# A newly arranged order of parts in one period of a software-pipelined graph network kernel

## The chip, the core and the metric

The kernel runs on one core of a Trainium2 chip. Such a core has a matrix engine (TensorE, PE in the profile, with its weight loads shown as PEld), a vector engine (VectorE, DVE), an engine for activation functions and copies (ScalarE, ACT), a general engine (GpSimd, POOL) and an engine that issues DMA transfers here (SyncE, SP). Each works through its own list of instructions in the order in which the program gives them, and semaphores make one engine wait for another. Matmul results land in eight banks of a small memory called PSUM, from which the other engines read them. The metric is the device time of one execution in microseconds.

## The reference, cut to what matters

Sixteen graphs of 512 nodes with 256 features go through four layers of graph networks, each with a normalization before it and a residual sum after it.

```python
h = relu(layernorm(x));  x = x + L0(h, adj)   # transition = adj*exp(leaky_relu(si+sj)), row-normalized; two hops
h = relu(layernorm(x));  x = x + L1(h, adj)   # A = exp(leaky(8*tanh((s_i+s_j)/8)))*adj, normalized; A @ h @ w
h = relu(layernorm(x));  x = x + L2(h, adj, adj)  # 8-head attention, scores times 2*adj, softmax, output product
h = relu(layernorm(x));  x = x + L3(h, adj)   # relu([h, adj @ h / deg] @ W.T)
```

## The kernel before, in words

One graph (batch `g`, 0 to 15) is one item of a pipeline. Its work is cut into 528 named parts, such as `turn:26` (TensorE transposes softmax tile 26 of 32). A part is the work of one engine and signals one semaphore of its name. The string `ORDER` (line 35 on) lists the parts of one period, each as name, index and lag. `build_sequence` (line 99) runs through the string 19 times; in run `t` a part with lag `l` works on batch `t - l`. So several batches are under way in one period: in the kernel before, layer 0 and 1 of a batch have lag 1, attention and layer 3 lag 2, and some of the last sums lag 3. Every engine's program filters its own parts out of this one sequence. The order of the string is therefore the order of instructions on each engine, and the waits are written beside each part, by name, so that they hold for any order. The PSUM banks are handed out in rotation along the sequence by `hand_out_banks` (line 149): a part that takes a bank waits for the reader of the bank's previous content.

The parts that matter below, in the order in which one batch meets them:

- Layer 0: `stats0`, `var0` (VectorE), `rstd0` (GpSimd), `norm0` (VectorE), `turn_h0` (TensorE transposes), `high0` (ScalarE, ReLU copy), `low0` (VectorE), the products `g_c` and `g_ab`, the hops `hop1` and `hop2`, and the sums `x1`. The layers 1, 2 and 3 begin with the same chain under their own digit.
- Layer 1: the product `y` (TensorE), `y_copy` (ScalarE), the row `s1` (TensorE, waits for `y_copy:3`), `s1_copy`, then on ScalarE per row block `t_tanh`, `t_pre` (Prelu), `t_exp`; `alpha1` (VectorE), `a_high1` (ScalarE), `a_low1` (VectorE); the aggregation `agg1` (TensorE), `inv2`, `scale2`, `x2` (VectorE).
- Attention: the products `qk` and `v`, `q_out`, `k_out`, `v_out` (ScalarE), `q_low`, `k_low` (VectorE), and 32 tiles: `score` (TensorE, four tiles each), `mask` (VectorE), `negate` (GpSimd), `exp` (ScalarE), `inverse` (VectorE), `scale` (GpSimd), `turn` (TensorE), `p_copy` (ScalarE). Eight tiles make a `weight` product (TensorE), `ctx` copies it (ScalarE), and `out2` (TensorE, two per batch) is the output product, summed up in `x_out2` (VectorE).
- Layer 3: the product `z` (TensorE), `z_copy` (ScalarE), the aggregation `adj3` (TensorE), `mix3` and `x3` (VectorE), then `store`.

In the trace, line 381 is `product3` (`y`, `z`, `qk`, `v`, `g_ab`, `g_c`), 401 `adj3`, 413, 419 and 420 the aggregations `hop1`, `hop2`, `agg1`, 428 `si` and `s1`, 440 the `turn_h` transposes, 499 `score`, 506 `turn`, 517 `weight`, 528 `out2`. On ScalarE 615 and 616 are `y_copy`, 620 `s1_copy`, 625 `t_tanh`, 629 `t_pre`, 632 `t_exp`, 605 `a_high`, 659 `exp`, 671 `p_copy`, 679 `ctx`.

On SP, `load_adj` waits until the batch two before has used its buffer (`mask`, `turn_adj`, `deg`), `load_x` until `x2:3` of the batch before is done.

Of the kernel before, what the change touches and what calls it, by code (L numbers as in the profile page):

```python
# [36 lines left out]
    stats0:1:1 var0:1:1 qk:0:2 stats0:2:1 stats0:3:1 x3:1:3 var0:2:1 rstd0:1:1 var0:3:1 deg:0:1 qk:1:2
    adj_copy:2:1 x3:2:3 rstd0:2:1 qk:2:2 q_out:0:2 mix3:3:3 norm0:0:1 norm0:1:1 norm0:2:1 q_low:0:2 turn_adj:3:1
    k_out:0:2 rstd0:3:1 k_low:0:2 norm0:3:1 turn_h0:0:1 score:0:2 turn_h0:1:1 turn_h0:2:1 q_out:1:2 deg:1:1
    q_low:1:2 mask:0:2 adj_copy:3:1 mask:1:2 x_bias:0:2 turn_h0:3:1 high0:0:1 negate:0:2 v:0:2 negate:1:2  # L40
    high0:1:1 low0:0:1 low0:1:1 exp:0:2 mask:2:2 v:1:2 negate:2:2 mask:3:2 inverse:0:2 v_out:0:2 score:1:2
    exp:1:2 negate:3:2 scale:0:2 v_out:1:2 g_c:0:1 exp:2:2 mask:4:2 qk:3:2 inverse:1:2 exp:3:2 negate:4:2
    mask:5:2 negate:5:2 exp:4:2 inverse:2:2 exp:5:2 turn:0:2 k_out:1:2 mask:6:2 g_c:1:1 g_bias:0:1 p_copy:0:2
    mask:7:2 inverse:3:2 scale:1:2 negate:6:2 scale:2:2 turn:1:2 inverse:4:2 score:2:2 k_low:1:2 scale:3:2
    turn:2:2 g_bias:1:1 mask:8:2 mask:9:2 g_c:2:1 negate:7:2 g_c:3:1 g_bias:2:1 g_bias:3:1 p_copy:1:2 exp:6:2
    turn:3:2 scale:4:2 inverse:5:2 negate:8:2 p_copy:2:2 mask:10:2 mask:11:2 exp:7:2 negate:9:2 exp:8:2
    scale:5:2 si:0:1 turn:4:2 inverse:6:2 scale:6:2 deg:2:1 exp:9:2 p_copy:3:2 inverse:7:2 score:3:2 scale:7:2
    mask:12:2 si_copy:0:1 p_copy:4:2 e_pre:0:1 g_ab:0:1 turn:5:2 e_pre:1:1 e_exp:0:1 turn:6:2 alpha0:0:1
    e_exp:1:1 inverse:8:2 g_copy:0:1 e_pre:2:1 alpha0:1:1 g_ab:1:1 a_high0:0:1 p_copy:5:2 e_pre:3:1 inverse:9:2
    negate:10:2 g_low:0:1 g_ab:2:1 mask:13:2 turn:7:2 a_low0:0:1 p_copy:6:2 e_exp:2:1 scale:8:2 g_copy:1:1  # L50
    mask:14:2 e_exp:3:1 mask:15:2 alpha0:2:1 g_copy:2:1 g_ab:3:1 negate:11:2 a_high0:1:1 negate:12:2 p_copy:7:2
    a_high0:2:1 negate:13:2 turn:8:2 negate:14:2 g_low:1:1 x_bias:1:2 alpha0:3:1 g_low:2:1 score:4:2 negate:15:2
    a_high0:3:1 g_copy:3:1 a_low0:1:1 scale:9:2 exp:10:2 a_low0:2:1 a_low0:3:1 g_low:3:1 inverse:10:2 exp:11:2
    p_copy:8:2 exp:12:2 scale:10:2 turn:9:2 inverse:11:2 mask:16:2 weight:0:2 mask:17:2 scale:11:2 p_copy:9:2
    exp:13:2 negate:16:2 negate:17:2 inverse:12:2 hop1:0:1 turn:10:2 hop1:1:1 mask:18:2 inverse:13:2 exp:14:2
    deg:3:1 ctx:0:2 exp:15:2 scale:12:2 turn:11:2 hop1:2:1 sum1:0:1 mask:19:2 inverse:14:2 scale:13:2 inv1:0:1
    sum1:1:1 inverse:15:2 mix1:0:1 turn:12:2 turn:13:2 inv1:1:1 exp:16:2 negate:18:2 exp:17:2 scale:14:2
    turn:14:2 hop1:3:1 inverse:16:2 scale:15:2 sum1:2:1 inverse:17:2 u_high:0:1 p_copy:10:2 u_low:0:1 inv1:2:1
    mix1:1:1 mix1:2:1 sum1:3:1 p_copy:11:2 inv1:3:1 p_copy:12:2 p_copy:13:2 p_copy:14:2 turn:15:2 score:5:2
    p_copy:15:2 u_high:1:1 scale:16:2 mix1:3:1 mask:20:2 turn:16:2 u_low:1:1 exp:18:2 mask:21:2 scale:17:2  # L60
    p_copy:16:2 mask:22:2 inverse:18:2 negate:19:2 negate:20:2 u_high:2:1 u_high:3:1 scale:18:2 turn:17:2
    mask:23:2 p_copy:17:2 u_low:2:1 exp:19:2 u_low:3:1 negate:21:2 exp:20:2 inverse:19:2 negate:22:2 x_bias:2:2
    weight:1:2 scale:19:2 score:6:2 negate:23:2 exp:21:2 turn:18:2 mask:24:2 mask:25:2 inverse:20:2 x_bias:3:2
    hop2:0:1 inverse:21:2 mix2:0:1 ctx:1:2 turn:19:2 hop2:1:1 exp:22:2 mask:26:2 negate:24:2 scale:20:2
    scale:21:2 negate:25:2 inverse:22:2 scale:22:2 exp:23:2 p_copy:18:2 p_copy:19:2 x1:0:1 turn:20:2 stats1:0:1
# [938 lines left out]
```

How the kernel before makes its waits and increments, by code:

```python
        @block.sync  # L303
# [28 lines left out]
                        (bias_o[:, :], rows(bo, D)),  # L332
                        (bias_qk[:, 0, :], bq.rearrange("(c p) -> p c", p=P)),
                        (bias_qk[:, 1, :], bk.rearrange("(c p) -> p c", p=P)),
                        (raw_bv, bv.rearrange("(c p) -> p c", p=P)),
                    ):
                        sp.dma_start(dst, src).then_inc(s_raw_late, 16)
            for name, i, g in SEQUENCE:
                par = g % 2
                if name == "load_x":
                    sp.wait_ge(done["x2"], at("x2", NT - 1, g - 1))
                    sp.dma_start(x_raw[:, :, :], x_v[g]).then_inc(s_x_in, 16)
                    if g == 0:
                        weights()
                elif name == "load_adj":
                    sp.wait_ge(done["mask"], at("mask", TILES - 1, g - 2))
                    sp.wait_ge(done["turn_adj"], at("turn_adj", NT - 1, g - 2))
                    sp.wait_ge(done["deg"], at("deg", NT - 1, g - 2))
                    sp.dma_start(adj[par][:, :, :], adj_v[g]).then_inc(s_adj_in[par], 16)
                elif name == "store":
                    sp.wait_ge(done["x3"], at("x3", NT - 1, g))
                    sp.dma_start(out_v[g], x[par][:, :, :]).then_inc(s_stored[par], 16)
            for par in range(2):
                sp.wait_ge(s_stored[par], 16 * B // 2)
# [339 lines left out]
        @block.gpsimd  # L695
        def _(pool):
            pool.memset(ident[:, :], 0.0).then_inc(s_clear, 1)
            pool.wait_ge(s_clear, 1)
```

## Time and profile before

| what | value |
|---|---|
| time, median of 3 runs | 1632.78 us (1632.65 to 1634.37) |
| the profiled execution | 1633.13 us, span of its trace 1631.3 us |
| TensorE matmuls busy | 1507.4 us, 92% |
| VectorE busy | 1263.0 us, 77% |
| ScalarE busy | 1189.2 us, 73% |
| GpSimd busy | 727.8 us, 45% |
| DMA engines | 7.3% of their span |
| chain that ended last | TensorE 83%, ScalarE 8%, VectorE 5% |

The profile is one execution. A busy share is a mean over stages in which different engines end last, so the rows below are taken stage by stage. A row of the view in order of time gives the start of an instruction or of a merged group, its length, engine, source line, operation, what it writes and reads, its shape and count, and in square brackets the idle time ahead of it with the engine and line that ended the wait. The records of matmuls overlap a little, so the start of the next row says better than a length what a part costs.

### The profile page before, as it was taken

The numbers are of one execution on the slowest core, as the hardware profiler recorded it, in microseconds if no ns is written. First come the engines' busy times: TensorE is split into PE (matmuls) and PEld (weight loads), VectorE is DVE, ScalarE is ACT, GpSimd is POOL, SyncE is SP. The second block draws the span as 40 slices with busy tenths as digits, with TensorE's granted clock in tenths as the row PEclk, the third lists the DMA queues.
The fourth block names the chain that finished last, engine by engine and source line by source line (L and its number), as shares of the span: only waits on it lengthen the run. The fifth ranks groups of instructions, "written<-read, shape, count | busy, mean of one in ns | idle before, by whom it ended". The sixth has DMA issues, their size and how long they took to land.

```text
span 1631.3 us, 34788 instructions
## 1 busy us (share of the span) xinstructions
PE 1507.4 (92%) x11932; PEld 1259.6 (77%) x11932; DVE 1263.0 (77%) x3973; ACT 1189.2 (73%) x2765; POOL 727.8 (45%) x1607
## 2 busy tenths in 40 slices
...
DMA packets 30205, 39.71 MB, mean 24 GB/s; under 512 B 2000, under 2 KB 21456, under 8 KB 30032
## 3 DMA queue, kind: packets, MB, share of 16 engines
...
## 4 chain that ended last, share of the span: by engine, by line
PE 83%; ACT 8%; DVE 5%; issue 2%; DMA 1%; SPq 0%; POOL 0%; POOLq 0%; ACTq 0%; DVEq 0%
PE bank L381 26%; PE bank L506 13%; PE bank L517 7%; PE bank L401 7%; PE bank L499 6%; PE bank L413 6%; PE bank L420 6%; PE bank L419 6%; PE bank L528 3%; PE bank L440 3%; ACT alpha L625 2%; PE bank L460 2%; ACT scores L659 1%; DVE alpha L813 1%; DVE scores L895 1%
## 5 line engine op out<-in xcount | busy, mean ns | idle before, releaser
L729 POOL TENSOR_SCALAR scores<-scores,inverse 128x512 f32<-128x512 f32 x512 | 368.6, 726 | 150.6 <-DVE inverse L900 150.5
L895 DVE CUSTOM_DVE_ANT_0 scores<-bank,adj 128x512 f32<-128x512 f32 x512 | 339.0, 684 | 59.6 <-PE bank L499 36.4
L659 ACT ACTIVATE scores<-scores,minus_peak 128x512 f32<-128x512 f32 x512 | 376.2, 752 | 3.7 <-POOL minus_peak L724 1.7
L671 ACT COPY probs_t<-bank 128x512 f32<-128x512 f32 x512 | 285.8, 614 | 33.1 <-PE bank L506 33.1
L506 PE MATMUL bank<-ident,scores 128*128 128x128 f32 x2048 | 286.5, 275 | 6.7 <-POOL scores L729 3.5
L710 POOL TENSOR_SCALAR var_eps<-mean_var 128x1 f32<-128x1 f32 x256 | 62.2, 243 | 504.9 <-DVE mean_var L772 501.1
L506 PEld LDWEIGHTS bank<-ident,scores 128*128 128x128 f32 x2048 | 230.9, 140 | 56.9 <-issue 22.5
L575 ACT ACTIVATE ht<-bank 128x512 fp32r<-128x512 f32 x128 | 69.2, 592 | 190.8 <-PE bank L440 190.8
L724 POOL TENSOR_SCALAR minus_peak<-peak 128x1 f32<-128x1 f32 x512 | 113.3, 225 | 205.0 <-DVE peak L895 202.3
L381 PE MATMUL bank<-wg,ht 128*128 128x258 f32 (+1 forms) x768 | 163.0, 356 | 12.1 <-DVE dmax L949 11.6
L714 POOL TENSOR_TENSOR rstd<-var_eps,minus_half 128x1 f32<-128x1 f32 x256 | 152.6, 596 | 21.3
L381 PEld LDWEIGHTS bank<-wg,ht 128*128 128x128 f32 x768 | 121.0, 195 | 37.1 <-DVE dmax L949 11.9
L381 PE MATMUL bank<-w3t,ht 128*128 128x512 f32 x384 | 123.6, 493 | 24.5 <-ACT ht L575 24.5
L381 PEld LDWEIGHTS bank<-w3t,ht 128*128 128x128 f32 x384 | 94.4, 251 | 50.5 <-issue 27.8
L419 PE MATMUL bank<-value_low,alpha_high 128*128 128x256 f32 x512 | 129.9, 285 | 0.0
L420 PE MATMUL bank<-value_high,alpha_low 128*128 128x258 f32 x512 | 129.6, 285 | 0.0
L499 PE MATMUL bank<-k,q 32*128 32x512 f32 x1536 | 124.4, 424 | 5.1 <-DVE peak L895 4.7
L792 DVE SCALAR_TENSOR_TENSOR ht<-bank,ht 128x512 fp32r<-128x512 f32 x128 | 83.6, 685 | 55.2 <-ACT ht L575 54.9
L517 PE MATMUL bank<-probs_t,v 128*32 128x256 f32 x2048 | 123.8, 382 | 1.0 <-ACT probs_t L671 0.9
L401 PE MATMUL bank<-z,adj_t 128*128 128x256 f32 x512 | 115.6, 379 | 0.0
L659 ACT ACTIVATION_READ_ACCUMULATOR scores<-scores,minus_peak 128x1 f32 x512 | 113.4, 221 | 0.0
L900 DVE RECIPROCAL inverse<-sums 128x1 f32<-128x1 f32 x512 | 76.7, 156 | 40.5 <-ACT scores L659 39.3
...
## 6 DMA issues: line engine op xcount, KB each, us to landing
...
x_raw<-in_x_dram SPq DMA_DIRECT2D x16, 512.0 KB, 3.8
out_dram<-x SPq DMA_DIRECT2D x16, 512.0 KB, 3.3
...
probs_t<-in_L_gnn_W_dram SPq DMA_DIRECT2D x1, 512.0 KB, 6.9
...
```

The lines of the kernel that those rows point to most:

```text
L381: last = pe.matmul(to, left(a, c), right(b, c), start=(n == 0 and c == 0), stop=(n == 2 and c == DC - 1))
L401: last = pe.matmul(to, weights[:, j, i * P:(i + 1) * P], values[:, j, :], start=(j == 0), stop=(j == NT - 1))
L419: pe.matmul(to[:, 0:D], alpha_high[:, j, i * P:(i + 1) * P], low[:, j, 0:D], start=False, stop=False)
L420: last = pe.matmul(to[:, 0:width], alpha_low[:, j, i * P:(i + 1) * P], high[:, j, :], start=False, stop=(j == NT - 1))
L499: last = pe.matmul(to[head][:, :], q[a][mine, c, r * P:(r + 1) * P], k[b][mine, c, :], start=(n == 0), stop=(n == 2))
L506: last = pe.transpose(to[:, c * P:(c + 1) * P], scores[:, i % RING, c * P:(c + 1) * P], ident[:, :])
L517: last = pe.matmul(to[head * HD:(head + 1) * HD, 0:2 * P], v[:, c, lo:lo + HD], probs_t[:, i % 2, head, c, :], start=(c == 0), stop=(c == ...
L659: act.activation(scores[:, s, :], scores[:, s, :], ACT.Exp, bias=minus_peak[:, s:s + 1], accum_out=sums[:, s:s + 1]).then_inc(done["exp"], 1)
L671: act.copy(probs_t[:, unit % 2, head, :, half * P:(half + 1) * P], bank[b][:, :].rearrange("p (c n) -> p c n", n=P)).then_inc(done["p_copy ...
L714: pool.tensor_tensor(rstd[layer][:, i:i + 1], var_eps[:, layer, i:i + 1], minus_half[:, :], ALU.pow)\
L729: pool.tensor_scalar(scores[:, s, :], scores[:, s, :], inverse[:, s:s + 1], 0.0, ALU.mult, ALU.add)\
L895: dve.tensor_tensor_reduce(scores[:, s, :], bank[b][:, :], adj[par][:, r, :], MASK_SCALE, LOWEST, ALU.mult, ALU.max, peak[:, s:s + 1]).the ...
```

## The change

Only the string `ORDER` differs. It holds the same 528 parts; their order is new, and the place where the period begins (and with it the lags) too. In the new string the period begins behind `y:3` of layer 1, layers 0 and 1 up to there have lag 0, the rest of layer 1 up to `norm2` and the attention lag 1, the end of the attention and layer 3 lag 2. All programs, buffers, waits and instructions stay as written; the banks follow the new sequence. The order was made with durations measured on TensorE.

The diff, cut to the stretch from `y` to `adj3` and the place of the loads:

```diff
 ORDER = """
-    stats0:0:1 turn_adj:2:1 high2:1:2 low2:1:2 mix3:2:3 adj_copy:0:1 x3:0:3 var0:0:1 adj_copy:1:1 rstd0:0:1
...
-    p_copy:30:2 turn_h1:3:1 p_copy:31:2 x_out2:0:2 high1:0:1 high1:1:1 low1:0:1 low1:1:1 weight:3:2 y:0:1
-    stats3:0:2 y:1:1 ctx:3:2 y_copy:0:1 var3:0:2 stats3:1:2 var3:1:2 dinv:0:2 y_copy:1:1 y:2:1 y_low:0:1
-    y_copy:2:1 y:3:1 out2:1:2 y_copy:3:1 rstd3:0:2 y_low:1:1 s1:0:1 y_low:2:1 s1_copy:0:1 x3:3:3 t_tanh:0:1
-    t_tanh:1:1 rstd3:1:2 norm3:0:2 norm3:1:2 x_out2:1:2 stats3:2:2 turn_h3:0:2 var3:2:2 turn_h3:1:2 t_tanh:2:1
-    stats3:3:2 var3:3:2 rstd3:2:2 norm3:2:2 rstd3:3:2 norm3:3:2 turn_h3:2:2 t_pre:0:1 t_pre:1:1 turn_h3:3:2
-    t_exp:0:1 high3:0:2 low3:0:2 high3:1:2 low3:1:2 alpha1:0:1 t_exp:1:1 t_tanh:3:1 t_pre:2:1 a_high1:0:1
-    t_pre:3:1 z:0:2 t_exp:2:1 alpha1:1:1 y_low:3:1 z:1:2 store:0:3 a_low1:0:1 t_exp:3:1 alpha1:2:1 a_high1:1:1
-    a_high1:2:1 alpha1:3:1 a_low1:1:1 a_high1:3:1 a_low1:2:1 z:2:2 a_low1:3:1 z:3:2 z_copy:0:2 agg1:0:1 inv2:0:1
...
-    turn_h2:0:1 norm2:1:1 norm2:2:1 load_adj:0:0 load_x:0:0 norm2:3:1 turn_h2:1:1 mix3:1:2 turn_h2:2:1
-    turn_h2:3:1 high2:0:1 low2:0:1 adj3:2:2 adj3:3:2 turn_adj:0:0 turn_adj:1:0
+    scale:28:2 exp:30:2 y_copy:1:1 turn:27:2 negate:31:2 p_copy:26:2 load_adj:0:0 y_low:1:1 inverse:29:2
+    y_copy:2:1 exp:31:2 y_copy:3:1 scale:29:2 inverse:30:2 turn:28:2 s1:0:1 p_copy:27:2 p_copy:28:2 inverse:31:2
+    s1_copy:0:1 turn:29:2 out2:0:2 x_out2:0:2 scale:30:2 p_copy:29:2 t_tanh:0:1 t_tanh:1:1 y_low:2:1 stats3:0:2
+    var3:0:2 scale:31:2 turn:30:2 t_pre:0:1 t_tanh:2:1 y_low:3:1 stats3:1:2 turn:31:2 p_copy:30:2 t_exp:0:1
+    var3:1:2 rstd3:0:2 t_pre:1:1 p_copy:31:2 rstd3:1:2 t_pre:2:1 norm3:0:2 t_exp:1:1 t_tanh:3:1 norm3:1:2
+    alpha1:0:1 alpha1:1:1 a_high1:0:1 t_pre:3:1 a_low1:0:1 t_exp:2:1 weight:3:2 t_exp:3:1 a_high1:1:1 ctx:3:2
+    alpha1:2:1 alpha1:3:1 a_high1:2:1 turn_h3:0:2 turn_h3:1:2 a_high1:3:1 out2:1:2 a_low1:1:1 a_low1:2:1
+    a_low1:3:1 x_out2:1:2 stats3:2:2 var3:2:2 agg1:0:1 stats3:3:2 var3:3:2 agg1:1:1 inv2:0:1 scale2:0:1 agg1:2:1
+    store:0:3 x2:0:1 stats2:0:1 rstd3:2:2 inv2:1:1 norm3:2:2 turn_h3:2:2 scale2:1:1 var2:0:1 rstd3:3:2 norm3:3:2
+    turn_h3:3:2 agg1:3:1 x2:1:1 high3:0:2 stats2:1:1 high3:1:2 var2:1:1 low3:0:2 low3:1:2 z:0:2 rstd2:0:1
+    inv2:2:1 z:1:2 norm2:0:1 scale2:2:1 z:2:2 x2:2:1 z:3:2 turn_h2:0:1 inv2:3:1 rstd2:1:1 z_copy:0:2 scale2:3:1
+    x2:3:1 stats2:2:1 load_x:0:0 var2:2:1 rstd2:2:1 norm2:1:1 z_copy:1:2 stats2:3:1 var2:3:1 turn_h2:1:1
+    z_copy:2:2 norm2:2:1 turn_h2:2:1 z_copy:3:2 rstd2:3:1 norm2:3:1 turn_h2:3:1 stats0:0:0 high2:0:1 adj3:0:2
...
+    exp:28:1 negate:29:1 negate:30:1 weight:2:1 exp:29:1 turn:25:1 p_copy:24:1 deg:3:0 scale:27:1 ctx:2:1 y:0:0
+    y:1:0 turn:26:1 p_copy:25:1 y_copy:0:0 y_low:0:0 inverse:28:1 mask:31:1 y:2:0 y:3:0
 """
```

TensorE's parts of one period from `y:0` on, read out of both strings (a plus marks the batch before, a minus the one after):

```
before: y0 y1 y2 y3 out21+ s10 turn_h30+ turn_h31+ turn_h32+ turn_h33+ z0+ z1+ z2+ z3+ | agg10 agg11 agg12 agg13
 adj30+ adj31+ turn_h20 turn_h21 turn_h22 turn_h23 adj32+ adj33+ turn_adj0- turn_adj1- turn_adj2- qk0 qk1 qk2
 turn_adj3- turn_h00- | score0 turn_h01- turn_h02- turn_h03- v0 v1 score1 g_c0- qk3 turn0 ... score7 turn22 turn23
 hop23- turn24 turn25 weight2 turn26 turn27 turn28 out20 turn29 turn30 turn31 turn_h10- ... turn_h13- weight3
after:  y0 y1 turn26+ y2 y3 turn27+ turn28+ s10 turn29+ out20+ turn30+ turn31+ weight3+ turn_h30+ turn_h31+ out21+
 | agg10 agg11 agg12 turn_h32+ turn_h33+ agg13 z0+ z1+ z2+ z3+ turn_h20 turn_h21 turn_h22 turn_h23 adj30+ adj31+
 adj32+ adj33+ turn_adj0- turn_adj1- qk0 qk1 turn_h00- ... turn_h03- turn_adj2- turn_adj3- | score0 g_c0- g_c1-
 score1 qk2 g_c2- turn0 ... hop23- weight1 turn22 turn23 turn_h10- score7 turn_h11- ... turn_h13- turn24 weight2 turn25
```

## Rows read from the trace of the kernel before

**Rows 1.** Busy us (instructions) by engine in A, B, C; then PEclk, DMA, GB/s
```profile
745.51:763.19 17.68, 13.72 (x73) 11.44 (x70) 12.88 (x31) 13.93 (x31) 3.12 (x8) 0.90 0.28 90
763.19:782.90 19.71, 19.71 (x125) 17.81 (x124) 15.44 (x49) 5.11 (x9) 7.56 (x17) 1.00 0.09 27
782.90:842.32 59.42, 58.71 (x554) 48.10 (x553) 49.79 (x167) 54.94 (x133) 35.18 (x75) 1.00 0.01 2
```

**Rows 2.** Waits of TensorE: us in total, times, longest
```profile
PE bank L440 <- DVE z L786: 39.2, 32, 2.4
```

**Rows 3.** TensorE in order of time (start, us, instructions), from A into B
```profile
750.23 0.60 PE L428 MATMUL bank<-ident,s 128*128 128x128 f32 x4
...
753.26 0.44 PE L440 MATMUL bank<-ident,z 128*128 128x128 f32 x2 [1.99 <-DVE z L786]
754.12 0.44 PE L440 MATMUL bank<-ident,z 128*128 128x128 f32 x2 [0.43 <-DVE z L786]
756.10 7.24 PE L381 MATMUL bank<-w3t,ht 128*128 128x512 f32 x24 [1.54 <-ACT ht L575]
763.19 0.64 PE L413 MATMUL bank<-value_high,alpha_high 128*128 128x258 f32 x4
...
768.92 3.62 PE L401 MATMUL bank<-z,adj_t 128*128 128x256 f32 x16
...
777.93 4.38 PE L381 MATMUL bank<-ht,wqkv 128*128 128x512 f32 x18
782.15 0.60 PE L460 MATMUL bank<-ident,adj 128*128 128x128 f32 x4
```

**Rows 4.** ScalarE in order of time, stretch A
```profile
748.70 0.17 ACT L615 ACTIVATE s<-bank 128x1 f32<-128x1 f32 x1 [0.28 <-PE bank L381]
748.77 0.37 ACT L616 CAST value_high<-bank 128x256 fp32r<-128x256 f32 x1
750.87 0.59 ACT L620 COPY u<-bank 128x512 f32<-128x512 f32 x1 [1.73 <-PE bank L428]
751.49 1.95 ACT L625 ACTIVATE alpha<-u,s 128x512 f32<-128x512 f32 x3
753.35 1.13 ACT L629 ACTIVATE alpha<-alpha 128x512 f32<-128x512 f32 x2
...
759.60 1.66 ACT L605 CAST alpha_high<-alpha 128x512 fp32r<-128x512 f32 x3
```

**Rows 5.** ScalarE in order of time, stretch C
```profile
812.61 0.46 ACT L679 COPY ctx<-bank 128x256 f32<-128x256 f32 x1
812.86 0.83 ACT L659 ACTIVATE scores<-scores,minus_peak 128x512 f32<-128x512 f32 x1
...
813.58 0.81 ACT L659 ACTIVATE scores<-scores,minus_peak 128x512 f32<-128x512 f32 x1
...
815.34 2.58 ACT L671 COPY probs_t<-bank 128x512 f32<-128x512 f32 x5
```

**Rows 6.** TensorE in order of time, end of stretch C
```profile
833.15 1.93 PE L517 MATMUL bank<-probs_t,v 128*32 128x256 f32 x32
835.01 1.53 PE L506 MATMUL bank<-ident,scores 128*128 128x128 f32 x12
836.38 0.60 PE L528 MATMUL bank<-wo_t,ctx 128*128 128x256 f32 x2
...
838.11 1.47 PE L506 MATMUL bank<-ident,scores 128*128 128x128 f32 x12
```

**Rows 7.** TensorE in order of time: product y of batches 0, 1 and 15
```profile
67.54 5.50 PE L381 MATMUL bank<-wy,ht 128*128 128x258 f32 x24 [1.35 <-ACT ht L575]
...
161.37 2.91 PE L381 MATMUL bank<-wy,ht 128*128 128x258 f32 x22
...
1523.77 3.15 PE L381 MATMUL bank<-wy,ht 128*128 128x258 f32 x24
```

**Rows 8.** DMA issues: KB each, median us from issue to landing
```profile
x_raw<-in_x_dram SPq DMA_DIRECT2D x16, 512.0 KB, 3.8
```

78 lines of the change are left out of this document (37 added, 41 removed).

## The prediction, made before the changed kernel ran

> **What bounds the kernel now.** I cut one period of the steady state (product `y:0` of batch 7 to `y:0` of batch 8) into three stretches and read the busy time of each engine in them first [rows 1]. A runs from `y:0` to `agg1:0` (layer 1's attention is built), B from `agg1:0` to `score:0`, C from `score:0` to the next `y:0` (the softmax tiles). TensorE fills B completely (19.71 of 19.71 us) and C nearly (58.71 of 59.42), but only 13.72 of A's 17.68 us, and A alone has a lower clock (0.90). No other engine is full: ScalarE comes nearest, with 54.94 of 59.42 us in C. So TensorE is the bound, and what a new order can win lies in A, plus waits in C that hide in stretched records.
>
> The waits of TensorE come next, then its instructions in order of time. The longest wait is that of the transposes of layer 3's normalized rows (`turn_h3`) for VectorE: 39.2 us in 32 times [rows 2]. In A it stands as 1.99 and 0.43 us, and the product `z` behind it waits 1.54 us more for ScalarE [rows 3]: 3.96 us in a period. Then `z` takes from 756.10 to 763.19, 7.09 us for 24 matmuls 512 wide, while 18 of the same size take 4.22 us in `qk` at 777.93 (to 782.15, where the next transposes begin), so 1.41 us for six and 5.6 us for `z` [rows 3]. The rest, 1.5 us, is clock: A is the stretch that reads 0.90 [rows 1]. Together A loses 5.5 us of a period of (1523.77 - 161.37) / 14 = 97.3 us [rows 7].
>
> The cause is an order in which nothing stands between the last `out2` and `z` but one short transpose group: `out2:1`, then statistics, rstd on GpSimd, normalization, transposes and ReLU copies follow each other while TensorE has no other work.
>
> **The change part by part.** Same instructions, so TensorE's work per period stays; only neighbours change. Relative to `y:0` the new order moves `turn:26` to `turn:31`, `out2:0` and `weight:3` from C into A, moves `z` and two of the four `turn_h3` from A into B, and trades `qk:2` (B to C) for three `turn_h0` (C to B).
>
> Prices on TensorE, start to start: a turn 0.46 us (three from 835.01 to 836.38), `out2` 1.73, `weight` 1.86 [rows 6], `qk` 1.41, `z` 5.6 at full clock, a two-transpose `turn_h` half a turn, 0.22. Prices on ScalarE, start to start: exp 0.72, probability copy (`p_copy`) 0.48 (five in 2.58 us, one alone 0.67), `ctx` 0.25 [rows 5]; `y_copy` 0.44 (0.17, then 0.37 begun 0.07 later), `s1_copy` 0.62, tanh 0.62, the Prelu and the later exponential 0.52, `a_high1` 0.52 [rows 4].
>
> *Stretch A.* `agg1` gets its weights from the ScalarE chain s1_copy, four tanh, four Prelu, four exponentials, four `a_high1`, and no order shortens it. I walked ScalarE through the new order from `y:0` on. Up to `y_copy:3` it has three `p_copy`, one `ctx`, four `y_copy`, two exp: 1.44 + 0.25 + 1.76 + 1.44 = 4.9 us, so `s1` runs from 5.0 to 5.4. Then come two `p_copy`, `s1_copy`, `p_copy:29`, three tanh, one Prelu, `p_copy:30`, one exponential, one Prelu, `p_copy:31`; this ends at 11.4. `weight:3` needs `p_copy:31`, and TensorE, with three turns and `out2:0` after `s1`, was through at 8.6; it waits about 2.8 us (part of it already at `turn:31`, whose bank `y_low:2` frees, queued on VectorE behind `x_out2:0`). `weight:3` ends at 13.3, two `turn_h3` at 13.7. `out2:1` needs `ctx:3`, which stands on ScalarE behind eight more steps of the chain: 11.4 + 7 x 0.52 + 0.62 + 0.25 = 15.9. So TensorE waits another 2.1 us, and `agg1:0` starts at 15.9 + 1.73 = 17.7; the last `a_high1` (16.9) is ready by then. A takes 17.7 us, as before: the old wait on layer 3 goes, and waits for `p_copy:31` and `ctx:3` take its place. Low end 16.7, if ScalarE enters A with `p_copy:24` and `ctx:2` already done; high end 19.7, if it enters 2 us late.
>
> *Stretch B.* 19.71 + 5.6 + 0.44 - 1.41 + 0.66 = 25.0 us. Here is the gain: what was exposed in A is now covered. `out2:1` to `turn_h3:2` (statistics, rstd, normalization) lies beside `agg1:0` to `agg1:2`, three quarters of (768.92 - 763.19), 4.3 us, against the 3.0 us that pass now from the end of `out2:1` (`s1`'s start) to `turn_h3:2` [rows 3]; ReLU copies beside `agg1:3`; and `x2`, statistics and `norm2` of layer 2 beside `z`, 5.6 us. If a cover failed, its price would be the wait seen now, at most 1.5 us; I take 0. Two queues are passed. On SP, `load_adj` is issued far earlier than its use, and `load_x` waits for `x2:3` as it does now. But `stats0:0` now follows `x2:3` by some 3 us on VectorE and the load takes 3.8 us to land [rows 8], so VectorE may stand still up to 1.5 us with `low2`, `mix3`, `norm0` queued behind it; their first reader, `qk:0`, comes after four `adj3` (two in 3.46 us, the row's 3.62 less the overlap), 6.9 us later [rows 3], so 0 on the path, at most 1.5.
>
> *Stretch C.* TensorE loses six turns, `out2:0`, `weight:3` and three `turn_h0` and gains `qk:2`: 59.42 - 2.76 - 1.73 - 1.86 - 0.66 + 1.41 = 53.8 us, if every wait inside C stays. From below: ScalarE's 54.94 us less two exp and eight `p_copy` is 49.7 us [rows 1, 5], and the first exp comes some 2.3 us after `score:0`, 52.0; walking the parts through with the prices above gave me 51. I take 52.3, nearer to the lower end because the walk found only short waits, and keep 51 to 53.8.
>
> *Clock.* A still has some 5 us of waits, in four pieces instead of three. I take half of what the clock costs now, 0.8 us, between 0 and 1.5. The Trainium skill, page "TensorE: Matmul & The Clock Gate", section "Part 1: The HAM clock gate", says that the clock is cut to half after idleness and comes back under sustained work; the trace agrees as far as it shows a slow `z` behind 3.96 us of waits. By that rule alone one could hope that shorter pieces keep the clock up (term 0, about 1599) or fear that it falls as now (term 1.5, about 1620).
>
> *Sum.* Period: 17.7 + 25.0 + 52.3 + 0.8 = 95.8 us against 97.3. Start: `y:0` of batch 0 at 67.5 stays, since the same layer 0 precedes it alone [rows 7]. The first period has no older batch in A and B, and takes 161.37 - 67.54 = 93.8 us now [rows 7]; C gets 7.1 us shorter in it (59.4 to 52.3) and B 0.75 (`qk:2` against `turn_h0`): 86.0. Then 14 x 95.8 = 1341.2. After the last `y:0` the profile has 1631.3 - 1523.77 = 107.5 us; `z` and two `turn_h3` of the batch before, hidden in A's chain until now, come on top in B: 113.5. Span 67.5 + 86.0 + 1341.2 + 113.5 = 1608.2. The profiled execution lies 1.8 us above its span (1633.1) and the median 0.3 below that: 1610 us.
>
> **The rivals.** First, slower: ScalarE, not TensorE, sets the period. In the new order its work from the first exp to the last `a_high1` is nearly gapless, and every microsecond by which it is late at `y:0` goes into A one to one, fourteen times. If C keeps its waits (53.8) and ScalarE enters A 2 us late, the period is 19.7 + 25.0 + 53.8 + 0.8 = 99.3 and the time 1661. It decides from a period of 97.6 on, 1.8 us above mine. For it: the 54.94 us of 59.42, and three places in A where TensorE waits for ScalarE. Against: B leaves ScalarE nearly idle (5.11 us of 19.71), so lateness isn't carried from period to period. Chance 0.20.
>
> Second, the stall only moves: A as computed, C keeps all its waits, 53.8: period 97.3, time about 1632. For it: A's length doesn't change. Chance 0.08.
>
> Third, better than mine: C at 51, no loss of clock, and ScalarE early in A (17.7 down to 16.7): period 92.7 to 93.7, time 1566 to 1580. For it: the covers in B have room. Against: C would have to run without a gap. Chance 0.22.
>
> That the change doesn't do what it says can't be weighed by itself: a table is exchanged, and the waits stay as they are written.
>
> **How the numbers follow.** The forecast, period 94 to 97, has 0.50. Rivals: 0.20 slower, 0.08 same, 0.22 better. About 0.2% (3.3 us) is what a measurement of this kernel can tell from no change. Faster 0.72, same 0.08, slower 0.20. The range reaches from the better rival's low end, 1568, to 1650, a period of 98.6 us, which leaves part of the slower one out.
>
> **What would show it.** Right: no wait of `turn_h3` for VectorE in the steady state; `z` in about 5.6 us; TensorE waiting in A at `s1`, `weight:3` and `out2:1` for ScalarE's `y_copy`, `p_copy` and `ctx`; A near 17.7, B near 25, C between 51 and 54. Wrong: a wait before `z` or `turn_h2` in B, a C of 54 or more with ScalarE gapless, or an A under 16, which would mean that I have ScalarE's chain wrong.

## The result, and the profile after

The changed kernel takes 1608.28 us (1607.14 to 1609.13) against 1633.08 us for the kernel before on the same chip: a ratio of 0.9846 [0.9829, 0.9863], 1.5% faster. The profiled execution took 1608.27 us, its span is 1606.5 us; 1610 had been forecast, with a span of 1608.2.

First the three stretches of batch 7, from `y:0` to `agg1:0` (A), to `score:0` (B) and to the next `y:0` (C), in the view that answers [rows 1]: length, then busy us and instructions of TensorE's matmuls, its weight loads, VectorE, ScalarE and GpSimd, then granted clock, DMA share, GB/s.

```profile
727.62:744.61 16.99, 14.15 (x107) 11.20 (x106) 10.52 (x27) 16.27 (x39) 5.38 (x11) 0.90 0.32 94
744.61:769.96 25.35, 25.31 (x154) 22.55 (x153) 19.69 (x60) 7.80 (x14) 8.24 (x20) 1.00 0.07 22
769.96:822.89 52.93, 52.92 (x488) 43.40 (x489) 46.91 (x161) 49.04 (x121) 32.06 (x69) 1.00 0.01 2
```

A is hardly shorter (16.99 after 17.68), B is longer by 5.6 us and C shorter by 6.5. What changed in A is who fills it: ScalarE is now busy for 16.27 of its 16.99 us, TensorE still waits there, and the granted clock is 0.90 as before. In C TensorE has no idle time at all.

Over batches 1 to 14 the starts of the same three parts give these means, from which all later comparisons are made (us):

| kernel | first `y:0` | first period | A | B | C | period | after the last `y:0` |
|---|---|---|---|---|---|---|---|
| before | 67.5 | 93.8 | 18.21 | 19.71 | 59.39 | 97.31 | 107.5 |
| forecast | 67.5 | 86.0 | 17.7 | 25.0 | 52.3 | 95.8, with 0.8 of clock | 113.5 |
| after | 66.2 | 88.0 | 17.21 | 25.39 | 52.95 | 95.55 | 114.5 |

The waits of TensorE, in the view of [rows 2] (us in all, times, the longest):

```profile
PE bank L517 <- ACT probs_t L671: 27.7, 17, 1.7
...
PE bank L506 <- DVE value_low L828: 11.2, 15, 0.8
PE bank L528 <- ACT v L679: 9.5, 15, 2.0
...
PE bank L440 <- DVE z L786: 3.3, 2, 2.9
```

The wait of layer 3's transposes for VectorE fell from 39.2 us in 32 times [rows 2] to 3.3 in two, which come after the last batch. Three waits in every period took its place: `turn:31` for a bank that `y_low:2` frees (0.75 us each), `weight:3` for the copy `p_copy:31` (1.7), `out2:1` for `ctx:3`. In order of time TensorE shows them so, to be laid beside [rows 3]:

```profile
738.48 3.45 PE L517 MATMUL bank<-probs_t,v 128*32 128x256 f32 x32 [1.73 <-ACT probs_t L671]
741.86 0.77 PE L440 MATMUL bank<-ident,z 128*128 128x128 f32 x4
743.00 0.67 PE L528 MATMUL bank<-wo_t,ctx 128*128 128x256 f32 x2 [0.36 <-ACT v L679]
...
744.61 0.82 PE L413 MATMUL bank<-value_high,alpha_high 128*128 128x258 f32 x4
...
749.09 0.60 PE L440 MATMUL bank<-ident,z 128*128 128x128 f32 x4
...
751.04 5.71 PE L381 MATMUL bank<-w3t,ht 128*128 128x512 f32 x24
756.60 1.03 PE L440 MATMUL bank<-ident,h 128*128 128x128 f32 x8
```

Four things are to be seen. `z` stands in B, has no wait ahead of it and takes 5.56 us to the next start, where it took 7.09 [rows 3]. `weight:3` is the slow product now: 3.38 us to the next start, where the kernel before needs 1.86 [rows 6]; behind its waits it runs at the lower of TensorE's two clock levels, 1.2 instead of 2.4 GHz (the granted clock is at half from 738.74 on; A's mean of 0.90 comes from this). `out2:1`, at 743.00, is released by `ctx:3`. And the transposes ahead of `z`, at 749.09, wait for nothing. ScalarE in the same time, the view of [rows 4] (each row: start, us, and in brackets idle time ahead, of which there is none):

```profile
737.64 0.70 ACT L671 COPY probs_t<-bank 128x512 f32<-128x512 f32 x1
...
741.85 0.73 ACT L605 CAST alpha_high<-alpha 128x512 fp32r<-128x512 f32 x1
742.36 0.49 ACT L679 COPY v<-bank 128x256 f32<-128x256 f32 x1
742.62 1.27 ACT L605 CAST alpha_high<-alpha 128x512 fp32r<-128x512 f32 x2
```

`p_copy:31` (737.64) and `ctx:3` (742.36) stand in one gapless queue with the chain of layer 1's attention. A is as long as this queue up to `ctx:3`, plus one `out2`.

The products `y:0` of batches 0, 1 and 15 answer [rows 7]:

```profile
66.24 0.55 PE L381 MATMUL bank<-wy,ht 128*128 128x258 f32 x1 [1.35 <-ACT ht L575]
...
154.26 0.61 PE L381 MATMUL bank<-wy,ht 128*128 128x258 f32 x3
...
1491.98 0.49 PE L381 MATMUL bank<-wy,ht 128*128 128x258 f32 x2
```

### The profile page after: what moved, and what is told of

It is laid out like the page before. It is cut to its first block, busy times and chain, and to the rows that moved or that the text cites. A ratio compares the mean times of both kernels' runs of the same rounds, so it can differ in the third digit from the quotient of the medians.

```text
span 1606.5 us, 34788 instructions
## 1 busy us (share of the span) xinstructions
PE 1503.0 (94%) x11932; PEld 1250.9 (78%) x11932; DVE 1251.5 (78%) x3973; ACT 1175.2 (73%) x2765; POOL 730.4 (45%) x1607
## 3 DMA queue, kind: packets, MB, share of 16 engines
q8 instruction: 98, 1.61, 0.4%
## 4 chain that ended last, share of the span: by engine, by line
PE 76%; ACT 19%; DVE 1%; issue 1%; POOL 1%; ACTq 0%; POOLq 0%; DVEq 0%
PE bank L381 22%; PE bank L506 11%; PE bank L499 7%; PE bank L401 7%; PE bank L413 6%; PE bank L420 6%; PE bank L419 6%; ACT probs_t L671 4%; PE bank L517 4%; PE bank L440 3%; ACT scores L659 3%; ACT alpha L625 2%; PE bank L528 2%; ACT alpha L629 2%; ACT alpha L632 2%; PE bank L460 2%
## 5 line engine op out<-in xcount | busy, mean ns | idle before, releaser
L729 POOL TENSOR_SCALAR scores<-scores,inverse 128x512 f32<-128x512 f32 x512 | 364.1, 718 | 147.6 <-DVE inverse L900 147.2
L659 ACT ACTIVATE scores<-scores,minus_peak 128x512 f32<-128x512 f32 x512 | 382.4, 759 | 40.3 <-POOL minus_peak L724 38.4
L671 ACT COPY probs_t<-bank 128x512 f32<-128x512 f32 x512 | 301.5, 625 | 2.8 <-PE bank L506 2.8
L506 PE MATMUL bank<-ident,scores 128*128 128x128 f32 x2048 | 286.6, 276 | 14.3 <-DVE value_low L828 11.2
L724 POOL TENSOR_SCALAR minus_peak<-peak 128x1 f32<-128x1 f32 x512 | 119.2, 235 | 277.1 <-DVE peak L895 271.1
L517 PE MATMUL bank<-probs_t,v 128*32 128x256 f32 x2048 | 141.9, 424 | 27.7 <-ACT probs_t L671 27.7
L714 POOL TENSOR_TENSOR rstd<-var_eps,minus_half 128x1 f32<-128x1 f32 x256 | 150.9, 589 | 21.3
L517 PEld LDWEIGHTS bank<-probs_t,v 128*32 128x32 f32 x2048 | 69.5, 119 | 76.3 <-issue 46.2
L413 PE MATMUL bank<-value_high,alpha_high 128*128 128x258 f32 x512 | 94.8, 306 | 11.9 <-ACT alpha_high L605 11.9
L401 PEld LDWEIGHTS bank<-z,adj_t 128*128 128x128 f32 x512 | 96.1, 190 | 12.5
L381 PE MATMUL bank<-ht,wqkv 128*128 128x512 f32 x384 | 101.6, 407 | 0.2 <-DVE peak L895 0.2
```

The source lines that it names most:

```text
L381: last = pe.matmul(to, left(a, c), right(b, c), start=(n == 0 and c == 0), stop=(n == 2 and c == DC - 1))
L401: last = pe.matmul(to, weights[:, j, i * P:(i + 1) * P], values[:, j, :], start=(j == 0), stop=(j == NT - 1))
L413: pe.matmul(to[:, 0:width], alpha_high[:, j, i * P:(i + 1) * P], high[:, j, :], start=(j == 0), stop=False)
L506: last = pe.transpose(to[:, c * P:(c + 1) * P], scores[:, i % RING, c * P:(c + 1) * P], ident[:, :])
L517: last = pe.matmul(to[head * HD:(head + 1) * HD, 0:2 * P], v[:, c, lo:lo + HD], probs_t[:, i % 2, head, c, :], start=(c == 0), stop=(c == ...
L659: act.activation(scores[:, s, :], scores[:, s, :], ACT.Exp, bias=minus_peak[:, s:s + 1], accum_out=sums[:, s:s + 1]).then_inc(done["exp"], 1)
```

## The experiments

The theory that the experiments test: the gain needs both moves, `z` into B and the softmax's last parts into A; A is then set by ScalarE up to `ctx:3`, so that TensorE's lower clock in A costs nothing; and C is set by TensorE. The rivals are that one move alone would do, that the clock still costs, and that C follows ScalarE.

### One half alone: z moved, the softmax left

From the kernel before, only the last two `turn_h3`, layer 3's ReLU copies, `z` and `z_copy` are moved behind `agg1:2`:

```diff
     agg1:2:1
+    turn_h3:2:2 turn_h3:3:2
     agg1:3:1
+    high3:0:2 high3:1:2 low3:0:2 low3:1:2 z:0:2 z:1:2 z:2:2 z_copy:0:2
...
+    z:3:2 z_copy:1:2 z_copy:2:2 z_copy:3:2
     adj3:0:2
```

> The order of before; only z, its ReLU copies, z_copy and two turn_h3 are moved behind agg1. Theory (the gain needs both moves: ScalarE's chain sets stretch A, so work that leaves A must be replaced by other work): A falls only to about 14.7 us, because the last a_high1 is ready no earlier, B grows to about 25.7, C stays 59.4; period about 99.8 against 97.3, time about 1668 us. Rival (layer 3's uncovered chain alone costs the 5.5 us of A): A loses all of it, period about 92, time about 1555 us.

Measured: 1704.8 us, a ratio of 1.0448 [1.0433, 1.0464], a period of 102.3. Stretches A and B of batch 7, and TensorE where B begins:

```profile
774.13:785.91 11.78, 5.76 (x44) 5.29 (x41) 8.09 (x24) 8.50 (x21) 3.11 (x8) 0.94 0.41 134
785.91:817.12 31.21, 29.68 (x153) 26.00 (x153) 20.30 (x57) 10.93 (x20) 7.51 (x17) 0.86 0.05 18
```

```profile
785.91 0.55 PE L413 MATMUL bank<-value_high,alpha_high 128*128 128x258 f32 x1 [6.03 <-ACT alpha_high L605]
...
791.10 1.06 PE L413 MATMUL bank<-value_high,alpha_high 128*128 128x258 f32 x4
```

With nothing left in A for TensorE, `agg1:0` waits 6.03 us in one piece for ScalarE's chain and begins as soon as its first input is there; for the second it waits 1.53 us more, inside B. The other row shows what the wait brings: four matmuls of `agg1` take 1.06 us, 0.64 at full clock [rows 3], and B's granted clock is 0.86. A and B together take 42.9 us, 37.9 before. So one move alone loses, and the loss is the wait and the clock behind it, both on the path, since here nothing of ScalarE's hides them. The expected 1668 us had left both out of B: 25.7 us there, 31.1 came.

### The other half alone: the softmax moved, z put back

From the changed kernel, the chain from `x_out2:1` to `z_copy:3` stands ahead of `agg1:0` again:

```diff
+    x_out2:1:2 stats3:2:2 ... turn_h3:2:2 rstd3:3:2 norm3:3:2 turn_h3:3:2 high3:0:2 ... z:0:2 z:1:2 ... z_copy:3:2
     agg1:0:1
```

> The changed order, with layer 3's chain from x_out2:1 to z put ahead of agg1 again, all else as changed. Theory (agg1 and z cover each other's chains): the chain from out2:1 to z lies open again, 5.9 us, and z's 5.6 to 7.1 us come into A: A 28 to 30, B about 19.4, C 53; period 101 to 103, time 1690 to 1715 us. Rival (the place of z is indifferent, the new order of the softmax tiles made the gain): period within 1 us of 95.6, time under 1625 us.

Measured: 1793.8 us, 1.0993 [1.0975, 1.1011], a period of 107.8. TensorE's waits and its order ahead of `agg1`:

```profile
PE bank L440 <- DVE z L786: 52.7, 32, 2.9
PE bank L440 <- DVE h L786: 48.1, 53, 1.7
```

```profile
819.49 0.44 PE L440 MATMUL bank<-ident,z 128*128 128x128 f32 x2 [2.87 <-DVE z L786]
820.35 0.69 PE L440 MATMUL bank<-ident,z 128*128 128x128 f32 x2 [0.43 <-DVE z L786]
822.39 7.93 PE L381 MATMUL bank<-w3t,ht 128*128 128x512 f32 x24 [1.35 <-ACT ht L575]
830.16 0.64 PE L413 MATMUL bank<-value_high,alpha_high 128*128 128x258 f32 x4
```

The three waits of [rows 3] are all back, 4.65 us together (2.87, 0.43, 1.35) after 3.96, and with them the slow `z`: 7.77 us to the next start. A row that is small in the kernel before (4.4 us in all) is `h L786`, the normalization of layer 2: 48.1 us here. Without `z` beside it that chain lies open, too: `turn_h2` and the first two `adj3` take 4.4 us longer, which the expectation had left out (B at 19.4 us, 23.5 came). A and B take 54.8 us. C stays at 52.95, so C's gain doesn't depend on where `z` is.

### The old order inside C

From the changed kernel, the parts between `score:0` and `y:0` are sorted in the order that they have in the kernel before. TensorE does the same work in C as after the change, less one `qk` that the old order puts in B. First as it is, then with `low0:1`, whose place in the old order held up a bank, moved forward:

```diff
-    score:0:1 ... g_c:0:0 g_c:1:0 ... score:1:1 qk:2:1 ... g_c:2:0 ... turn:0:1 ...
+    qk:2:1 score:0:1 ... v:0:1 ... v:1:1 ... score:1:1 ... g_c:0:0 ... qk:3:1 ... turn:0:1 ...
```

> Stretches A and B in the changed order, the parts of stretch C in the order that before gave them (mask:31 placed behind mask:30, so that the banks come free). Theory (the prediction's split: C has 53.8 us if its old waits stay and 52.95 was measured): C 53.8 to 54, A and B unchanged, period about 96.5, time about 1621 us. Rival 1 (the order inside C is worth nothing): 1608 us within 3. Rival 2 (all of the gain comes from C): about 1633 us.

Measured: 1761.5 us, 1.0794 [1.0778, 1.081]; C takes 59.46 us, A 19.60, B 26.69. The heaviest row of TensorE's waits is one that the changed kernel doesn't have:

```profile
PE bank L381 <- DVE ht L792: 36.1, 15, 2.5
```

That is `v:0` waiting for the bank that `low0:1` frees, a conflict that my sorting made, so the run alone says little. With the conflict eased:

```diff
+    low0:1:0
     mask:0:1
```

> As e3_old_C, where v:0 waited 2.5 us for a PSUM bank that low0:1 reads, with low0:1 placed ahead of mask:0. Theory (the old order of C is slower by itself, whatever TensorE has left to do in it): C 56 to 57.5 us with six turns, out2:0 and weight:3 fewer than in before, ScalarE enters A late as in e3 (A 18 to 19.6), period 100 to 103, time 1670 to 1720 us. Rival (the bank was all of it): C 53 to 54, time 1608 to 1625 us.

Measured: 1712.8 us, 1.0485 [1.0468, 1.0503], a period of 102.56: 7.0 us longer than after the change. Its stretch C of batch 7:

```profile
822.26:879.02 56.76, 52.48 (x483) 42.26 (x483) 46.06 (x158) 49.91 (x121) 32.21 (x70) 1.00 0.07 22
```

TensorE has 52.48 us to do and C takes 56.76. Laying the starts of TensorE's parts side by side, as means of batches 2 to 13 (us; each part up to the next one's start, so that a wait ahead of a part counts with the part before it):

| in C | before | after | old order, bank eased |
|---|---|---|---|
| `turn` | 14.96 (32 of them, 0.47 each) | 11.29 (26, 0.43 each) | 12.30 (26, 0.47 each) |
| `turn_h1` (4) | 1.04 | 1.18 | 3.75 |
| `score:0` | 0.90 | 0.90 | 2.29 |
| whole C | 59.39 | 52.95 | 56.78 |

The old order keeps a turn at 0.47 us, the new one brings it to 0.43, 1.0 us for 26 of them. The larger part is at two other places: in the old order `turn_h1` takes 2.6 us longer once there is less TensorE work ahead of it, for VectorE's normalization and ScalarE's ReLU copies there became no less. The 1.4 us more behind `score:0` are the wait of `v:0` for its bank, what is left of the conflict with `low0:1` that my sorting made. So, also without this conflict, the new order inside C is a third piece of the change, beside the two moves, and it can't be had by moving `z` and the last turns alone.

### TensorE kept busy ahead of weight:3

From the changed kernel, twelve transposes into the free bank, whose result is overwritten, fill the wait for `p_copy:31`:

```diff
                     to = take(part)[0]
+                    if i == 3:
+                        for _ in range(12):
+                            pe.transpose(to[:, 0:P], ident[:, :], ident[:, :])
```

> The changed order; ahead of its wait for p_copy:31, weight:3 issues 12 transposes of the identity into its own bank, which its real products then overwrite. They fill the 1.7 us in which TensorE waits there. Theory (the half clock at weight:3 lies under ScalarE's chain and costs nothing): the clock stays at full speed in A, weight:3 takes 1.9 instead of 3.4 us, and the time stays 1608 us within 3. Rival (the clock is on the path): A loses 1.2 to 1.5 us, time about 1588 us.

Measured: 1609.5 us, 0.986 [0.9846, 0.9875]; A 17.23 us, as after the change. In order of time:

```profile
738.74 1.53 PE L512 MATMUL bank<-ident 128*128 128x128 f32 x12 [0.20 <-DVE value_low L831]
740.20 1.93 PE L520 MATMUL bank<-probs_t,v 128*32 128x256 f32 x32
742.07 0.66 PE L440 MATMUL bank<-ident,z 128*128 128x128 f32 x4
744.79 0.67 PE L531 MATMUL bank<-wo_t,ctx 128*128 128x256 f32 x2 [2.07 <-ACT v L682]
```

`weight:3` is back at 1.87 us and A's granted clock at 1.00 (row of A: `17.01` us, clock `1.00`), and nothing is won: the 1.5 us reappear as a longer wait of `out2:1` for `ctx:3`, 31.1 us in all instead of 9.5. The half clock on `weight:3` lies under ScalarE's queue. In 2 of the 14 periods A still takes 18.6 us, as after the change: there the half clock is on `out2:1`, ahead of which this run fills nothing.

### The copy and ctx:3 earlier

From the changed kernel, so that `ctx:3` leaves ScalarE's queue sooner:

```diff
-    p_copy:30:2 t_exp:0:1 var3:1:2 rstd3:0:2 t_pre:1:1 p_copy:31:2
+    p_copy:30:2 p_copy:31:2 t_exp:0:1 var3:1:2 rstd3:0:2 t_pre:1:1
...
-    t_exp:2:1 weight:3:2 t_exp:3:1 a_high1:1:1 ctx:3:2
+    weight:3:2 t_exp:2:1 ctx:3:2 t_exp:3:1 a_high1:1:1
```

> The changed order with p_copy:31 directly behind p_copy:30 and ctx:3 directly behind the third t_exp, so that ScalarE does them two and two steps earlier; ScalarE's sum stays. Theory (A ends when ScalarE has released weight:3 and out2:1 in its own order): out2:1 and agg1:0 start 1.0 to 1.2 us earlier, A about 16.0, time about 1592 us. Rival (ScalarE's sum alone sets A): the last a_high1 comes no earlier, agg1 waits inside for it, time 1608 us within 3.

Measured: 1607.8 us, 0.9846 [0.9831, 0.9861], so no gain, though `ctx:3` ends 0.9 us earlier (14.3 instead of 15.2 us after `y:0`). A alternates between 16.0 and 17.5 us. A longer one:

```profile
736.18 1.93 PE L517 MATMUL bank<-probs_t,v 128*32 128x256 f32 x32 [0.77 <-ACT probs_t L671]
738.04 0.65 PE L440 MATMUL bank<-ident,z 128*128 128x128 f32 x4
740.69 1.06 PE L528 MATMUL bank<-wo_t,ctx 128*128 128x256 f32 x2 [1.99 <-ACT v L679]
...
743.26 1.06 PE L528 MATMUL bank<-wo_t,v 128*128 128x256 f32 x2
743.75 0.71 PE L413 MATMUL bank<-value_high,alpha_high 128*128 128x258 f32 x1
```

The wait ahead of `weight:3` is shorter and that product is at full clock; the wait ahead of `out2:1` is longer, and now `out2:1` runs at half clock, 3.06 us instead of 1.61. There ScalarE no longer covers it: behind `out2:1` comes `agg1:0`. This happens in 7 of the 14 periods (in the other 7 the clock doesn't fall in A at all), and B is 0.45 us longer besides, since an `agg1` that starts earlier waits inside for its last inputs. So A's length up to `ctx:3` is ScalarE's, as the theory has it, and the clock costs as soon as its stretch falls behind that.

### The Prelu on VectorE

From the changed kernel, four of the chain's steps go from ScalarE to VectorE, whose 10.5 us of work leave it free for some 6 us of A:

```diff
-                    act.activation(alpha[:, i, :], alpha[:, i, :], ACT.Prelu, alpha=0.1).then_inc(done["t_pre"], 1)
+                    dve.scalar_tensor_tensor(out=alpha[:, i, :], in0=alpha[:, i, :], scalar=0.1, in1=alpha[:, i, :],
+                                             op0=ALU.mult, op1=ALU.max).then_inc(done["t_pre"], 1)
```

> The changed order with t_pre (Prelu, the larger of x and 0.1 x) computed on VectorE instead of ScalarE: four steps of 0.52 us leave ScalarE's chain in A, four of about 0.69 come to VectorE. Theory (ScalarE sets A): A falls by 1.5 to 2, to about 15.3, time 1578 to 1585 us. Rival (VectorE, 12.9 of 17.7 us busy in A, becomes the bound or its queue delays alpha1): A falls by under 0.5, time over 1600 us.

Measured: 1613.8 us, 0.9881 [0.9866, 0.9896], 0.3% slower than the changed kernel. `out2:1` waits longer for `ctx:3` than it did:

```profile
PE bank L528 <- ACT v L676: 17.4, 15, 2.5
```

17.4 us instead of 9.5: `ctx:3` ends 15.7 us after `y:0` instead of 15.2, although ScalarE has four steps fewer and 1.65 us less to do in A (14.62 after 16.27). VectorE takes the steps in its own order, between residual sums and statistics, and ScalarE, which waits for nothing in A after the change, now stands idle 2.1 us there, for the Prelu (1.3, the first row) and for the product that follows on VectorE (0.8):

```profile
ACT alpha L629 <- DVE alpha L866: 1.3, 2, 0.9
ACT alpha_high L605 <- DVE alpha L870: 0.8, 1, 0.8
```

Less work on the engine that sets a stretch doesn't shorten it where the chain now has to cross to another queue and back.

### ScalarE's gaps in C closed

The first experiment on C. ScalarE's longest wait in C after the change is 1.4 us ahead of an exp; its input chain is moved forward (on top of the earlier `ctx:3`):

```diff
-    scale:21:1 mask:24:1 exp:23:1 negate:24:1
+    mask:24:1 negate:24:1 scale:21:1 exp:23:1
...
-    var1:3:0 x_bias:3:1
+    negate:14:1 x_bias:3:1
```

> As e5, and in stretch C negate:24 (which waited behind scale:21 and rstd1:0 on GpSimd while ScalarE stood 1.4 us for it) ahead of scale:21, and x_bias:3 moved away from rstd1:3. Theory (ScalarE's idle time in C is on the path, too): C falls by 1 to 1.5 us against the changed kernel, time 1570 to 1577 us. Rival (TensorE bounds C, 50.2 us of work in 52.95): C falls by under 0.4, time as e5, about 1592 us.

Measured: 1609.9 us, 0.9858 [0.9844, 0.9873]. ScalarE's waits in C, first after the change, then in this run:

```profile
ACT scores L659 <- POOL minus_peak L724: 2.3, 2, 1.4
```

```profile
ACT scores L659 <- POOL minus_peak L724: 1.7, 2, 0.9
ACT ctx L679 <- PE bank L517: 1.0, 1, 1.0
```

C goes from 52.95 to 52.78 us, and the time isn't below the 1607.8 us of the run that this one builds on. The idle time of the one wait turns up at another, ahead of `ctx`, for TensorE: closing this wait of ScalarE gives 0.2 us of C at most.

### Fewer score terms, and half copies

Two runs that cut the work of one engine each in C. First TensorE's: two of three score terms.

```diff
-                    for n, (a, b) in enumerate(((0, 0), (0, 1), (1, 0))):
+                    for n, (a, b) in enumerate(((0, 0), (0, 1))):
```

> The changed order; the third of three terms of each score product (low part of q times k) is left out, so 32 of 96 matmuls per period are gone and the scores are less exact. TensorE has about 0.2 us less in each of 8 scores. Theory (TensorE with its waits for banks bounds C): C falls by 1.0 to 1.7 us, time 1583 to 1593 us. Rival (ScalarE bounds C): C falls by under 0.4, time over 1602 us.

Measured: 1609.4 us, 0.9857 [0.9842, 0.9872]. Then ScalarE's: eight of the probability copies at half their width.

```diff
+                    w = P // 2 if unit == 2 else P
-                    act.copy(probs_t[:, unit % 2, head, :, half * P:(half + 1) * P],
+                    act.copy(probs_t[:, unit % 2, head, :, half * P:half * P + w],
```

> The changed order; the p_copy of tiles 16 to 23 copies half of its columns (the other half keeps what tiles 0 to 7 left, so attention is wrong there), 8 x 0.2 us less for ScalarE in C. Theory (TensorE bounds C): C falls by under 0.4 us, time over 1602 us. Rival (ScalarE bounds C): C falls by 1.2 to 1.9 us, time 1580 to 1590 us.

Measured: 1608.05 us, 0.9848 [0.9831, 0.9864]. By their times both cuts do nothing. By their stretches they differ; C of batch 7, first with two terms, then with half copies:

```profile
769.40:821.56 52.16, 51.72 (x456) 41.83 (x457) 46.27 (x161) 49.07 (x121) 32.08 (x69) 1.00 0.01 1
```

```profile
771.76:824.71 52.95, 52.95 (x488) 43.40 (x489) 46.91 (x161) 47.56 (x121) 32.18 (x69) 1.00 0.01 2
```

Half copies take 1.5 us off ScalarE's busy time in C (47.56 after 49.04) and C stays at 52.95. Two terms take 0.8 us off C. A score and what it stretches behind it cost 0.90 us together with three terms and 0.67 with two, 1.9 us for eight; the other 1.1 us came back as short waits, 0.38 us behind `turn:5` and 0.23 behind `turn_h1:2` the longest. So in C the bound is TensorE, with the other engines a microsecond behind. Yet the period stayed: A and B grew by 0.85 us. In 9 of 14 periods `out2:1`, or `out2:1` and the first `agg1`, ran at half clock; after the change it is 2 of 14. Whether that alone ate the gain is the last run's question.

### Fillers ahead of both waits

The earlier `ctx:3`, six transposes ahead of `weight:3` and eighteen ahead of `out2:1`, so that neither product meets a lowered clock:

```diff
+                    if i == 3:
+                        for _ in range(6):
+                            pe.transpose(to[:, 0:P], ident[:, :], ident[:, :])
...
+                    if i == 1:
+                        for _ in range(18):
+                            pe.transpose(to[:, 0:P], ident[:, :], ident[:, :])
                     pe.wait_ge(done["ctx"], at("ctx", 2 + i, g))
```

> As e5_copy_and_ctx_earlier, where the half clock fell on out2:1 in every other period and took back what A had won; 6 transposes of the identity into its own bank ahead of weight:3's wait and 18 ahead of out2:1's wait keep TensorE busy. Theory (the clock, now on the path, took e5's gain): out2:1 takes 2.0 us in all periods, A 16.0, B about 25.9, period 94.9, time about 1598 us. Rival (agg1 waits for the last a_low1 anyway): B grows by what A loses, time 1606 to 1609 us.

Measured: 1603.3 us (1602.38 to 1604.26), 0.9819 [0.9805, 0.9834], 0.3% faster than the changed kernel (a period of 95.06 us after 95.55) and the fastest version that leaves nothing out. Its stretch A:

```profile
724.72:740.73 16.01, 15.05 (x131) 12.84 (x130) 9.41 (x25) 16.01 (x39) 5.40 (x11) 1.00 0.33 99
```

A is 16.01 us in every period, at a granted clock of 1.00 and with ScalarE busy for all of it. B gives 0.7 back (26.08): 0.4 in `agg1`, which waits inside for its last inputs, and 0.3 in the transposes beside it. The time lies between the theory's 1598 us and the rival's 1606. So the clock drop and the place of `ctx:3` were mended together; filling the wait ahead of `weight:3` alone, or moving `ctx:3` alone, had brought nothing. Fillers ahead of `out2:1` without the move weren't tried.

### Fillers, and two score terms

```diff
-                    for n, (a, b) in enumerate(((0, 0), (0, 1), (1, 0))):
+                    for n, (a, b) in enumerate(((0, 0), (0, 1))):
```

> The version with the filler transposes ahead of weight:3 and out2:1 and the earlier ctx:3 (1603.3 us), with two score terms in place of three; the third term, low part of k against high part of q, is left out of the computation. Without the fillers the same cut took 0.81 us off stretch C and gave nothing in time; there out2:1 ran at half clock in 9 of 14 periods, in the kernel after the change in 2. Theory 1, the cut pays and the half clock on out2:1 ate it: here, with no half clock in A, C is about 52.1, A stays at 16.0 and B at 26.1, so the time falls by 15 times 0.8 = 12 us to about 1591. Theory 2, what C gains comes back elsewhere, because another engine's work of the whole period is the bound: A or B grows by the same 0.8 us at full clock, and the time stays within 3 us of 1603.

Measured: 1590.27 us (1590.04 to 1590.72), 0.9737 [0.9723, 0.975], 13 us below the run with the fillers and three terms; theory 1 had said 12. The stretches of batch 7:

```profile
718.84:734.86 16.02, 15.07 (x131) 12.84 (x129) 9.40 (x25) 16.02 (x39) 5.38 (x11) 1.00 0.31 99
734.86:760.96 26.10, 25.97 (x156) 22.73 (x154) 20.86 (x62) 8.18 (x15) 8.24 (x20) 1.00 0.06 21
760.96:813.08 52.12, 51.66 (x456) 41.77 (x457) 46.09 (x161) 49.16 (x121) 32.01 (x69) 1.00 0.01 2
```

With A held at full clock, A and B don't move and C's 0.8 us come out whole in each period. C is TensorE's, and it was the half clock on `out2:1` that hid this in the run without fillers.

## Why the prediction was right

The sum was forecast 1.7 us above what came (span 1608.2 and 1606.5): start -1.3, first period +2.0, fourteen periods of -0.25 each -3.5, tail +1.0. That is closer than its terms deserve, since errors of both signs cancel.

- **The mechanism**: `z` and layer 3's chain moved under `agg1`, and the softmax's end filling A. Right: the row of 39.2 us [rows 2] is gone, `z` needs 5.56 us where 5.6 was forecast, and the runs with one half alone are both slower than the kernel before (1.045 and 1.099).
- **Stretch A**: 17.7 forecast, 17.21 measured. The places were right, `p_copy:31`, `ctx:3`, `out2:1`; `p_copy:31` ended at 10.7 instead of 11.4 and `ctx:3` at 15.2 instead of 15.9, so the whole error stands in the walk up to `p_copy:31`, which the prices there made 0.7 us too long. TensorE's waits for `weight:3` and `out2:1` were forecast at 2.8 and 2.1 us; 2.5 (0.75 of it at `turn:31`) and 0.4 came, since the half clock on `weight:3` took up the rest, and 2.07 at `out2:1` in the run that kept the clock up.
- **Stretch B**: 25.0 forecast, 25.39 measured; the 0.39 us are in `agg1`, 6.13 us for four instead of 5.74, which the sum had left at its old price. The covers held: no wait in B stands among TensorE's waits of the steady state.
- **Stretch C**: 52.3 forecast, 52.95 measured, inside 51 to 53.8, but the reason for the upper end was wrong. It took TensorE's removed work off the old stretch and called that the case "if every wait inside C stays". The run with the old order of C shows that waits don't stay when work is taken from between them. It leaves `qk:2` in B, so the same subtraction gives 52.4 us for its C; 56.8 came, 1.4 of it from the bank conflict, and A went from 17.2 to 18.8 us as well. A bound by subtraction holds only while TensorE's removed work doesn't uncover another engine's. The lower end, from ScalarE's 49.7 us, named the wrong engine: half copies left C where it was, and two score terms shortened it.
- **A turn's price**: 0.46 us from three turns in a row [rows 6]. That was right: start to start, turns 0 to 25 take 12.28 us in C before (0.47 each) and 11.29 after (0.43). Of the 1.0 us between them 0.9 stands at two turns, `turn:3` (0.87 before, 0.36 after) and `turn:4` (0.84 and 0.49). In the kernel before `si` and `score:3` wait behind them for VectorE:

```profile
796.00 0.65 PE L428 MATMUL bank<-ident,s_i 128*128 128x128 f32 x4 [0.27 <-DVE g L805]
...
797.32 0.97 PE L499 MATMUL bank<-k,q 32*128 32x512 f32 x12 [0.24 <-DVE peak L895]
```

  The new order has no wait of TensorE in C in the view of waits. That is about what C lies under 53.8 us, and the sum had it only as part of the 1.5 us that it took off without naming where. A turn in TensorE's order of time after the change:

```profile
799.65 1.91 PE L506 MATMUL bank<-ident,scores 128*128 128x128 f32 x16
801.49 1.93 PE L517 MATMUL bank<-probs_t,v 128*32 128x256 f32 x32
...
806.76 1.04 PE L506 MATMUL bank<-ident,scores 128*128 128x128 f32 x8
807.55 0.72 PE L413 MATMUL bank<-u_high,alpha_high 128*128 128x256 f32 x4
```

  Four turns ahead of a `weight` take 1.84 us, two ahead of a `hop1` 0.79: with no wait between, a turn costs 0.44 ahead of another turn, 0.53 ahead of a `weight` and 0.35 ahead of a `hop1`. The kernel before has the same three prices.
- **Clock**: 0.8 us forecast, between 0 and 1.5. Mis-sized: the drop still comes, at `weight:3`, and costs nothing there in 12 of 14 periods, since it lies under ScalarE's queue; in two periods it falls on `out2:1`, and A takes 18.6 us. In the mean that is 0.2 us. The trace agrees so far with the Trainium skill, page "TensorE: Matmul & The Clock Gate", section "Part 1: The HAM clock gate", that idleness halves the clock and sustained work restores it: the half clock follows the waits, and A has none where these are filled.
- **The rivals**: the slower one asked for a ScalarE that enters A late. It isn't late: C has no row of TensorE waiting for it. The run with the old order of C, with an A of 18.8 us and a C of 56.8, isn't an instance of it: there ScalarE itself waits 2.0 us for TensorE in A. The better one asked for an A of 16.7, no loss of clock and a C of 51; the first two can be had (16.0 us and a clock of 1.00, with fillers and an earlier `ctx:3`), C at 51 can't, since TensorE has no idle time in 52.95.
- **First period and tail**: 86.0 forecast, 88.0 measured. The sum let C shrink by 7.1 us, it shrank by 6.4; B there was to become 0.75 shorter and became 1.5 longer (22.8 after 21.3), and A, left as it was in the sum, gave 0.8 back. The tail is 1.0 us longer than forecast.

One thing stays open: which engine releases the short waits, 1.1 us together, that appear in C when the scores get cheaper. The longest, the 0.38 us behind `turn:5`, was seen in order of time, `qk:3` starting right behind VectorE's write of `g_low:3`; the others weren't followed.
